# A convolution's bias: written into every second PSUM bank by ScalarE instead of multiplied in by TensorE

### What does this kernel compute?

```python
def _L1_cond_ref(x, w, b):          # x: (16, 512, 1024), w: (16, 1, 1024), b: (1024,)
    K, D = w.shape[0], x.shape[-1]
    y = jax.lax.conv_general_dilated(x, w, window_strides=(1,), padding=[(K - 1, 0)],
                                     feature_group_count=D, dimension_numbers=('NWC', 'WIO', 'NWC'))
    return y + b

x = x + _L0_cond_ref(x, cond_2048, L0_cond_Wq, L0_cond_Wo)
x = x + _L1_cond_ref(x, cond_2048[:, None, :], L1_cond_b)
```

### Which lines change?

For the odd fills n from 9 to 127, ScalarE writes the bias, from a new SBUF tile in f32, into the bank as soon as it has evicted the fill eight before it, and the 24 products add to it. The bias product of these 60 fills is left out. TensorE waits there for the preset in place of the eviction. One more load brings the bias to all partitions.

```diff
+        bias_all = sb("bias_all", [P, T], F32)
...
+            sp.dma_start(bias_all[:], bias.rearrange("(o t) -> o t", o=1).to_broadcast([P, T])).then_inc(s_bias_all, 16)
             load_slabs(sp, x1, 1, xin[1], pre.s_in[1])
...
+        def preset_by_act(n):
+            return NBANK <= n < FILLS * ALL and n % 2 == 1
...
+            def preset(n):
+                if n == NBANK + 1:
+                    act.wait_ge(s_bias_all, 16)
+                n0 = (n // FILLS % CHUNKS * TC + n % FILLS * PER_BANK) * NG
+                act.wait_ge(s_res, n + 1 - NBANK)
+                act.activation(acc[n % NBANK][:].rearrange("p (t l) -> p t l", l=CH),
+                               bias_all[:, n0:n0 + PER_BANK * NG].unsqueeze(2).to_broadcast([P, PER_BANK * NG, CH]),
+                               ACT.Copy).then_inc(s_preset, 1)
...
                 for f in range(FILLS):
                     evict(FILLS * k + f)
+                    if preset_by_act(FILLS * k + f + NBANK):
+                        preset(FILLS * k + f + NBANK)
                 if k + NPART < ALL:
                     first(k + NPART)
...
-                    if at >= NBANK:
+                    if preset_by_act(at):
+                        pe.wait_ge(s_preset, (at - NBANK) // 2 + 1)
+                    elif at >= NBANK:
                         pe.wait_ge(s_res, at + 1 - NBANK)
-                    n0 = (q * TC + f * PER_BANK) * NG
-                    extra = pre.brow[:, n0:n0 + PER_BANK * NG].unsqueeze(2).to_broadcast([P, PER_BANK * NG, CH])
-                    pe.matmul(acc[at % NBANK][:], pick[:], extra, start=True, stop=False, skip_group_check=True)
+                    if not preset_by_act(at):
+                        n0 = (q * TC + f * PER_BANK) * NG
+                        extra = pre.brow[:, n0:n0 + PER_BANK * NG].unsqueeze(2).to_broadcast([P, PER_BANK * NG, CH])
+                        pe.matmul(acc[at % NBANK][:], pick[:], extra, start=True, stop=False, skip_group_check=True)
```

More of the change, by code:

```diff
@@ L863, in _, with build_conv @@
             run(dve, start, batch, end)
-def build_conv(nc, x1, pre, out):
+def build_conv(nc, x1, pre, bias, out):
     with ExitStack() as ctx:
@@ L890, in build_conv @@
         s_pick = sem("s_pick")
+        s_bias_all = sem("s_bias_all")
+        s_preset = sem("s_preset")
         s_first = sem("s_first")
@@ L1007, in build @@
         build_attention(nc, x, cond, wqT, woT, x1, pre, taps, bias)
-        build_conv(nc, x1, pre, out)
+        build_conv(nc, x1, pre, bias, out)
 def by_row(a):
```

### What does the profiler show before the change?

The page is one execution under the profiler, slowest core; times in us unless marked ns, Lnnn a source line. Parts: engine busy times, 40 slices in busy tenths (PEclk is TensorE's granted clock), DMA queues, the critical chain, the costliest instruction groups (busy, mean ns, idle before and its releaser), DMA issues. The chain is left out here.

```text
span 4301.1 us, 56950 instructions
## 1 busy us (share of the span) xinstructions
PE 4142.9 (96%) x18688; PEld 2980.0 (69%) x18688; DVE 2495.5 (58%) x2259; ACT 2850.6 (66%) x3905; POOL 2603.5 (61%) x1044
## 2 busy tenths in 40 slices
PE   6999999999999999999999999999999999999799
PEld 4776767667676766767676776767677676767598
DVE  4664655556465555645555565556556565656576
ACT  3775767667576766757676675767667575766465
POOL 3775756667575766757576675757667575766300
PEclk8999999999999999999999999999999999999899
DMA  3322333232233323223332323333332332332488
GB/s 98 84 69 59 89 84 91 62 93 70 61 87 84 94 62 91 70 67 81 84 94 69 89 65 75 80 78 94 74 84 69 75 82 72 94 74 59 128 281 269
DMA packets 285135, 385.34 MB, mean 90 GB/s; under 512 B 148915, under 2 KB 216115, under 8 KB 284726
## 3 DMA queue, kind: packets, MB, share of 16 engines
q1 hardware_dynamic: 284854, 381.57, 34.8%
HBM read 112.28 MB, written 67.11 MB: 42 GB/s over the span
## 5 line engine op out<-in xcount | busy, mean ns | idle before, releaser
L687 POOL TENSOR_TENSOR plo<-p,phi 128x1024 fp32r<-128x1024 f32 x1024 | 2598.1, 2549 | 1415.4 <-ACT phi L617 1403.3
L731 DVE TENSOR_REDUCE mrow<-misc 128x1 f32<-128x1024 f32 x1024 | 1214.2, 1217 | 1077.1 <-PE misc L461 1073.4
L615 ACT ACTIVATE p<-sc 128x512 f32<-128x512 f32 x2048 | 1110.7, 594 | 850.4 <-PE sc L498 616.2
L511 PE MATMUL pv<-phi,val 128*128 128x512 f32 x4096 | 1137.4, 399 | 42.3 <-issue 42.3
L617 ACT ACTIVATE phi<-p 128x1024 fp32r<-128x1024 f32 x1024 | 1086.3, 1061 | 32.5
L511 PEld LDWEIGHTS pv<-phi,val 128*128 128x128 f32 x4096 | 766.9, 188 | 252.2 <-issue 76.7
L497 PE MATMUL sc<-quer,keys 128*128 128x512 f32 x2048 | 916.7, 448 | 23.0 <-issue 17.4
L498 PE MATMUL sc<-quer,keys 96*128 96x512 f32 x2048 | 809.9, 395 | 0.0
L515 PE MATMUL pv<-plo,val 128*128 128x512 f32 x2048 | 648.7, 397 | 0.7 <-POOL plo L687 0.7
L461 PE MATMUL misc<-quer,keys 128*128 128x512 f32 x2048 | 599.7, 400 | 23.5 <-DMA keys<-lo 11.7
L497 PEld LDWEIGHTS sc<-quer,keys 128*128 128x128 f32 x2048 | 386.5, 189 | 200.2 <-issue 74.8
(11 more groups left out here) (66 smaller groups left out, 2647.4 us busy)
## 6 DMA issues: line engine op xcount, KB each, us to landing
keys<-hi SPq DMA_DIRECT2D x256, 256.0 KB, 3.2
quer<-mhi SPq DMA_DIRECT2D x256, 256.0 KB, 4.4
xb<-x SPq DMA_DIRECT2D x16, 2048.0 KB, 8.9
keys<-lo SPq DMA_DIRECT2D x128, 256.0 KB, 4.9
quer<-mlo SPq DMA_DIRECT2D x128, 256.0 KB, 3.8
xo<-x SPq DMA_DIRECT2D x64, 512.0 KB, 4.0
x<-xo SPq DMA_DIRECT2D x64, 512.0 KB, 5.0
xin<-x SPq DMA_DIRECT2D x16, 2048.0 KB, 13.4
```

Source lines behind the costliest of these rows:

```text
L511: pe.matmul(pv[:, half(h)], val[:, i, t, part, :], phi[:, t % NPHI, half(h)], start=(t == 0 and part == 0), stop=False)
L615: act.activation(p32[:, t % NP32, half(h)], sc[:, h, :], ACT.Exp, scale=SCALE).then_inc(s_p32, 1)
L687: pool.tensor_tensor(plo[:, t % NPLO, :], p32[:, t % NP32, :], phi[:, t % NPHI, :].bitcast(F32), ALU.subtract).then_inc(s_plo, 1)
L731: reduced = dve.tensor_reduce(mrow[:, q:q + 1], misc[:, k, :], AX.X, ALU.max)
```

### How long did it take before?

| | before |
|---|---|
| time, median of 3 (lowest to highest) | 4304.22 us (4303.06 to 4305.17) |
| time of the profiled execution | 4302.81 us |
| its span | 4301.1 us |
| granted clock of TensorE over the span, as a share of full speed | 0.993 |
| TensorE busy | 4142.9 us (96%) |
| ScalarE busy | 2850.6 us (66%) |
| VectorE busy | 2495.5 us (58%) |

### What did the forecast say?

The prediction took TensorE to bound the convolution: 4304.2 us less 13.2 us of bias products plus 0.8 us for waits, first banks and VectorE gives 4291.8 us, range 4289.5 to 4297.5; faster by over 0.2% had chance 0.80.

### Did it help?

About level: a run takes 0.16% less time than it did.

The changed kernel took 4297.71 us (median of 18 runs, 4294.98 to 4302.96) against 4304.67 us for the kernel before in the same runs: a ratio of 0.9984, interval 0.9977 to 0.9991. That is 7.0 us less, where 12.4 us less was forecast (4304.2 to 4291.8 us).

The account below looks back on a forecast made before the run.

Parts of the forecast that it names:

- 13.2 us less from TensorE: In the convolution on TensorE: 60 of 128 bias products, all on the path, go at 0.22 us each.
- 0.8 us given back: Allowance in all for longer input waits, the first banks, and VectorE while it still places taps.
- TensorE bounds the convolution: From about 4072 us to the end TensorE is busy 30.00 of 30 us; a two-bank chunk falls from 3.41 to 3.19 us.
- A preset costs ScalarE about 0.60 us and fits: 60 more ScalarE operations of 512 elements, estimated 0.60 us each; a chunk costs ScalarE 2.88 us plus some waits, against 3.19.
- ScalarE's waits for input: Six waits in the convolution, 8.7 us in all, should grow by about a microsecond each.
- the three slabs in flight: They cover a first part pushed back about 0.6 us plus VectorE's 2 x 1.26 us, and most longer input waits.
- the other close limit: Transfers in the convolution: share already 0.97 at 314 GB/s; six per cent less time means about 335 GB/s.
- The strongest way to no gain: Presets and longer input waits make ScalarE the bound, over 3.45 us a chunk, some 4308 us; within 0.2% 0.16, slower 0.04.

### Why was the prediction wrong?

The change takes 60 of 128 bias products off TensorE and gives ScalarE as many writes into PSUM. The prediction was 13.2 us less from TensorE, 0.8 us given back, so 4291.8 us. Measured were 4297.71 us, 7.0 us less than before. The main cause of the missing 6 us is a loop through the input loads that had been just hidden. It takes about 26.5 us for half a round (eight chunks) where TensorE, without its bias products, needs 25.5 us. With the loads issued some chunks earlier and nothing else changed, the same kernel took 4291.83 us beside 4296.41 us without that on the same chip, and 4304.80 us for the kernel before. On another chip it took 4295.14 us, where the kernel before took 4305.27 us.

- **TensorE bounds the convolution, and a bias product is worth 0.22 us: right.** A chunk of two banks went from 3.41 to 3.19 us wherever TensorE did not wait. With the early load the stretch of the convolution, from the start of its first product to the end of its last, fell from 220.2 to 207.9 and 208.3 us in two traces, 12.3 and 11.9 of the 13.2 us.
- **A preset costs ScalarE about 0.60 us and fits: right.** It took 603 ns. With the presets made and all bias products kept, the time was 4305.13 us against 4305.27 us, no difference. Working off its backlog in the changed kernel, ScalarE took 2.6 us a chunk (first parts at 4123.10, 4125.73 and 4128.34 us), where 2.88 us was reckoned.
- **ScalarE's waits for input (six, 8.7 us before) grow by about a microsecond each, and the three slabs in flight absorb most of it, so that 0.8 us is given back in all, the first banks and VectorE included: this step failed.** The waits grew from 8.7 to 12.6 us, 0.65 us each, less than supposed. But they were not absorbed: TensorE stood still ahead of six chunks, and the convolution gave back 5.7 us (13.2 less the 7.5 us that its stretch fell). The slack was not three slabs. ScalarE's timeline of the kernel before shows it (start us, us, operation, idle before):

```profile
4121.75 0.60 ACT L946 ACTIVATE stage<-acc 128x512 f32<-128x512 f32 x1 [1.12 <-PE acc L999]
4123.93 1.09 ACT L937 ACTIVATE first_part<-xin 128x1056 bf16<-128x1056 f32 x1 [1.57 <-DMA xin<-x]
4124.92 1.07 ACT L946 ACTIVATE stage<-acc 128x512 f32<-128x512 f32 x2
4125.88 1.08 ACT L937 ACTIVATE first_part<-xin 128x1056 bf16<-128x1056 f32 x1
4126.89 0.60 ACT L946 ACTIVATE stage<-acc 128x512 f32<-128x512 f32 x1
4128.59 0.60 ACT L946 ACTIVATE stage<-acc 128x512 f32<-128x512 f32 x1 [1.10 <-PE acc L999]
```

The input landed at 4123.93; 1.09 us for the first part and twice 1.26 us for VectorE's parts make that slab ready at about 4127.5. TensorE finished the half before it at 4128.6, where the last eviction stopped waiting for it, and went on with this slab at once. So about 1 us was left, not several. The change takes 8 x 0.22 = 1.8 us out of every half round on TensorE's side, nearly twice the slack. In the changed kernel the difference is TensorE's first wait, 0.8 us: the last product of one chunk starts at 4125.96 and the first of the next at 4126.82 us, where one follows another after 0.07 us. Five turns at 26.45 instead of 25.5 us add some 4.7 us; the two together are 5.5 of the 5.7 us that came back.

- **What the prediction did not see: the wait feeds itself.** It treated a late load as a delay of one slab. But ScalarE works in order, so two evictions stood behind the stuck first part; SyncE's queue sends the stage's stores only after the evictions that follow, and the next load only after the stores. A late landing makes the next load leave late. Left alone, such a loop doesn't cost once, it sets the rate: 26.45 us a turn over five turns, against 25.5 us for TensorE. With the presets left out (and the bias of those banks with them) the first three turns took 26.06 us each, against 26.55 us with them, so half a microsecond of each turn is the preset, and the rest was there already; before the change it lay under the 27.3 us that TensorE took.
- **The transfers as "the other close limit": right about the place, wrong about the kind.** The prediction set beside the busy share of 0.97 that the rate would have to rise by six per cent, to about 335 GB/s, and left it at that. Nearly that rate was available: with the early load the transfers ran at 321 to 329 GB/s in the five windows of 25 us from 4110 to 4235 us, with TensorE busy for at least 24.96 us of each, against 315 to 323 GB/s in the same windows of the changed kernel. What was short was the time between a load's issue and its use. Within a turn the transfer engines did count: the changed kernel moved 167 to 175 GB/s from 4126 to 4130 us, while stores and load were held back, and 342 GB/s on average from 4132 to 4150 us, while the load was under way.
- **The strongest way to no gain, ScalarE as the bound at over 3.45 us a chunk: did not come.** From 4080 us on ScalarE still waited for TensorE's results for 26.9 us in the changed kernel, and with the early load it was busy for 21 of 25 us while TensorE had no hole. The price put on it was also too high: 64 chunks at 3.45 instead of 3.41 us are 2.6 us, which gives 4306.8 us and not some 4308. Longer waits for the input did set the pace, but through the loop of the loads and not through ScalarE's own load of work.

The Trainium skill, page "DMA: Bandwidth & Descriptors", section "Queues, rings and completion order", says that each DMA engine consumes the descriptors of one queue in ring order. The traces agree: behind the four stores of a stage a load's second half lands 16.0 to 16.8 us after its issue, and when the load goes first, it is the stores that are late (the slowest store took 11.8 us to land instead of 10.1 us, and ScalarE waited 7.7 and 9.8 us for stores in the two runs).

The same page's section "Rules for kernel authors" advises to issue a DMA early and to wait on it late. This case puts a price on it: 4.6 us by the medians after the change, and nothing before it (4306.77 against 4305.27 us, ratio 1.0004 with 1 in its interval).

### What carries over to other kernels?

When an engine at 100% is relieved, look for the next loop that closes outside of it, not only for the next busy engine: follow a load from its landing, through everything that an in-order engine and an in-order queue put ahead of the next load, to the next landing, and compare that length with the new time of a turn. A wait for input that costs nothing today (here 1.5 us, six times) can mark such a loop, and its slack is the time from when the slab is ready to when the bounding engine takes it up. Here it paid to issue a load when its buffer had been read, and not when the results of that stage had been evicted and their stores issued; it paid only once TensorE was fast enough.

### What did the runs show of the hardware that was not expected?

- The attention, untouched in every kernel here, did not end at the same time in every execution: the first product of the convolution started at 4071.9 and 4072.1 us in the first two traces and at 4075.4 to 4077.6 us in the six later ones, with a mean granted clock of 0.993 of full speed in the first two and 0.992 in the six. That is up to 5.7 us, as much as the effect in question, and why the stretch of the convolution decided and not the total alone. It builds up on the way: one DMA of the attention was issued at 1246.0 to 1247.7 us in all eight traces, another at 3770.5 to 3776.2 us. What makes it is open.
- A write of 512 f32 elements by ScalarE into PSUM from SBUF took 603 ns, the eviction of as many the other way 591 ns. The Trainium skill, page "ScalarE: Activation LUTs", section "Step-by-step: what each stage is for", calls PSUM the lower-latency destination for ScalarE; no run here shows it, as the two operations read from different memories and in different patterns.
- Issuing four stores of 512 KB one behind the other held the SyncE queue for 0.53, 0.62, 1.03 and 1.36 us, 3.7 us with the gaps, ahead of a load that sets the pace.
